# Graph attention with residual LayerNorm: how banks are opened, where the mean row is split, and how the last unit is ordered

**Profiler page.** How to read it: one execution, slowest core, us unless ns; L and a number is a source line. 1 busy time by engine, 2 the same in 40 slices (tenths; PEclk the granted TensorE clock), 3 DMA queues, 4 the chain that set the end, 5 groups by cost and what they waited for, 6 DMA issues and landing times.

```text
span 217.7 us, 9389 instructions; the slowest of 8 cores (208.4 to 217.7 us)
## 1 busy us (share of the span) xinstructions
PE 177.0 (81%) x4327; PEld 165.8 (76%) x4327; DVE 170.4 (78%) x269; ACT 147.8 (68%) x181; POOL 29.6 (14%) x29
## 2 busy tenths in 40 slices
PE   7067695979695999999948399999999999999600
PEld 2066594969684899899848298999999899899600
DVE  0121479999999999999999943999999897590672
ACT  2154479963999999999938990199699789110031
POOL 2154565850000000000000000000310000000030
PEclk9859969699996799999996979999999999999985
DMA  5699959985899900000899920200004200000005
GB/s 66 104 240 314 371 119 225 268 355 177 258 212 341 325 28 3 3 3 6 205 306 206 337 114 5 99 3 6 3 5 131 68 6 3 3 5 6 3 0 193
DMA packets 11607, 27.90 MB, mean 128 GB/s; under 512 B 880, under 2 KB 5552, under 8 KB 11568
## 3 DMA queue, kind: packets, MB, share of 16 engines
q1 hardware_dynamic: 11568, 27.30, 43.3%
HBM read 25.17 MB, written 2.13 MB: 125 GB/s over the span
## 4 chain that ended last, share of the span: by engine, by line
PE 65%; DVE 12%; DMA 7%; issue 7%; SPq 4%; ACT 1%; POOL 1%; POOLq 0%; DVEq 0%
PE banks L1045 58%; DMA adj_in<-adjT 7%; DVE adj_code L584 5%; PE banks L1023 3%; SPq L305 2%; DVE neg L620 2%; DVE pos L614 2%; PE banks L1002 2%; SPq L327 1%; ACT sign L475 1%; DVE scaled L643 1%; PE banks L1017 1%; PE banks L991 1%; POOL rstd L403 1%; POOLq L72 0%
## 5 line engine op out<-in xcount | busy, mean ns | idle before, releaser
L1045 PE MATMUL banks<-val_rows,neg 128*128 128x65 f16 x2048 | 111.6, 197 | 10.0 <-issue 10.0
L475 ACT ACTIVATE sign<-s_bc,big_d 128x1024 fp8e4<-128x1024 f32 x113 | 119.0, 1134 | 0.0
L1045 PE MATMUL banks<-val_rows,pos 128*128 128x65 f16 x2048 | 111.0, 197 | 6.4 <-DVE neg L620 6.0
L1045 PEld LDWEIGHTS banks<-val_rows,neg 128*128 128x128 fp8e4 x2048 | 86.2, 100 | 10.5 <-issue 10.5
L1045 PEld LDWEIGHTS banks<-val_rows,pos 128*128 128x128 fp8e4 x2048 | 85.9, 100 | 8.9 <-issue 8.9
L614 DVE TENSOR_TENSOR pos<-sign,adj_code 128x1024 int32<-128x1024 int32 x32 | 40.7, 1271 | 0.8 <-issue 0.5
L620 DVE SCALAR_TENSOR_TENSOR neg<-sign,adj_code 128x1024 int32<-128x1024 int32 x32 | 39.5, 1236 | 0.0
L584 DVE TENSOR_SCALAR adj_code<-adj_in 128x1024 uint8<-128x1024 int32 x32 | 22.6, 751 | 11.6 <-DMA adj_in<-adjT 11.6
L403 POOL TENSOR_TENSOR rstd<-var_eps,minus_half 128x4 f32<-128x4 f32 (+1 forms) x3 | 4.8, 1593 | 161.0 <-DVE var_eps L808 161.0
L495 ACT ACTIVATE expo<-head 128x512 f32<-128x512 f32 x7 | 4.4, 626 | 25.0 <-DVE head L679 25.0
L982 PE MATMUL banks<-w_aug,xT_sb 128*128 128x136 f32 x64 | 9.4, 312 | 8.4 <-DVE w_aug L708 6.9
(11 more groups left out here) (93 smaller groups left out, 122.9 us busy)
## 6 DMA issues: line engine op xcount, KB each, us to landing
adj_in<-adjT SPq DMA_DIRECT2D x32, 512.0 KB, 10.8
s_bc<-s_rows SPq DMA_DIRECT2D x7, 512.0 KB, 8.7
xT_sb<-xT SPq DMA_DIRECT2D x4, 512.0 KB, 12.0
xT_sb<-x SPq DMA_DIRECT2D x2, 1024.0 KB, 13.1
out<-xT_sb SPq DMA_DIRECT2D x4, 256.0 KB, 2.7
out<-xT_sb SPq DMA_DIRECT2D x2, 512.0 KB, 3.3
w_aug<-w SPq DMA_DIRECT2D x1, 256.0 KB, 2.9
neg<-a_src SPq DMA_DIRECT2D x1, 128.0 KB, 5.6
```

What stands on the lines that cost most here:

```text
L475: a = act.activation(sign[:, m % SRING, i, :].bitcast(F8), s_bc[:, u % SBR, :], ACT.Relu, bias=big_d[:, h, CJ * c + i:CJ * c + i + 1], sca ...
L1045: i = pe.matmul(slot_of(u, it, g), mask[:, m % RING, k, it * P:(it + 1) * P].bitcast(F8), val_rows[:, u % H, g, j, lo:lo + C], start=False ...
```

**Old kernel.**

| what | value |
|---|---|
| time, median of 3 runs | 223.72 us (223.41 to 226.13) |
| profiled execution, span of its slowest core | 217.7 us |
| spans of the 8 cores | 208.4 to 217.7 us |
| granted TensorE clock, mean by core | 0.912 to 0.934 |
| TensorE products busy | 177.0 us (81%) |
| VectorE busy | 170.4 us (78%) |
| ScalarE busy | 147.8 us (68%) |
| GpSimd busy | 29.6 us (14%) |
| share of the chain that ended last | PE 65%, DVE 12%, DMA 7%, issue 7% |

**Task.**

```python
Wh = (X @ W).reshape(B, N, H, F)                      # B 8, N 2048, H 4, F 64
e = leaky_relu(e_src[:, :, None, :] + e_dst[:, None, :, :], 0.2)
e = where(adj > 0, e, -1e9)
alpha = softmax(e, axis=2)
out = layernorm(x + elu(einsum('bijh,bjhf->bihf', alpha, Wh)))
```

**Change tried.** Three things. First, the clearing products go: the first product of a bank carries `start=True` instead. Second, the three parts of the mean row lie on partitions 0, 32 and 64 of one tile, against a tile of ones that is zero on all other rows, so that one product of 65 rows per bank adds all three; the split into parts is done by GpSimd in six operations instead of by VectorE in five. Third, the last unit is summed not chunk by chunk over all eight tiles, but in three groups of tiles (0 to 3, 4 to 6, and 7 alone, in banks of the other set), each over all four chunks; the end works on these three groups, with ScalarE normalizing seven tiles in place of five and VectorE one in place of three. The widened waits on `consts_made` are not shown.

```diff
@@ -113,10 +113,10 @@
         x_mean = sb("x_mean", [P, 2, DC], F32)
         fold = sb("fold", [P, H, C], F32)
         ones = sb("ones", [P, P], F32)
-        fold_part = sb("fold_part", [P, 3, H, C], BF16)
+        fold_part = sb("fold_part", [P, H, C], BF16)
+        fold_mid = sb("fold_mid", [P, H, C], BF16)
         fold_rest = sb("fold_rest", [P, 2, H, C], F32)
-        one_row = sb("one_row", [P, P], BF16)
-        zeros = sb("zeros", [P, SLOTS * C], F16)
+        one_rows = sb("one_rows", [P, P], BF16)
         id32 = sb("id32", [P, P], F32)
 
         row = sb("row", [P, 2, NI, C], F32)
@@ -160,6 +160,8 @@
         sT_turned = aux[0:H * NJ, 0, 0:P]
 
         def bank_of(u, it, g):
+            if u == NU - 1 and it == NI - 1:
+                return 2 * g
             return UNIT_BANKS * (u % 2) + 2 * g + it // SLOTS
 
         def slot_of(u, it, g):
@@ -167,7 +169,8 @@
             return banks[:, bank_of(u, it, g), first:first + C]
 
         def bank_sums(u, lo, hi, g):
-            return banks[:, bank_of(u, lo, g), 0:(hi - lo) * C].rearrange("p (t c) -> p t c", c=C)
+            first = lo % SLOTS * C
+            return banks[:, bank_of(u, lo, g), first:first + (hi - lo) * C].rearrange("p (t c) -> p t c", c=C)
 
         def unit_sums(u, g):
             first = bank_of(u, 0, g)
@@ -252,8 +255,9 @@
         VECTOR_PIECES = 1
         SCALAR_HIGHS = VPIECES
 
-        END = [(t, t + SLOTS) for t in range(0, NI, SLOTS)]
-        END_SCALAR = NI - 3
+        END = [(0, SLOTS), (SLOTS, NI - 1), (NI - 1, NI)]
+        END_SCALAR = NI - 1
+        FOLD_ROWS = 65
         NFACTOR = 5
         XWIDTHS = [XB >> (i + 1) for i in range(3)]
         NXSUM = NX - 1 + len(XWIDTHS)
@@ -408,9 +412,11 @@
             pool.memset(fold[:, :, F:C], TINY).then_inc(fold_made, 1)
             pool.memset(minus_half[:, :], -0.5).then_inc(consts_made, 1)
             pool.memset(half_power[:, :], 0.5).then_inc(consts_made, 1)
-            pool.memset(one_row[:, :], 1.0).then_inc(consts_made, 1)
-            pool.memset(zeros[:, :], 0.0).then_inc(consts_made, 1)
-            pool.wait_ge(consts_made, 6)
+            pool.memset(one_rows[:, :], 0.0).then_inc(consts_made, 1)
+            for i in range(3):
+                pool.wait_ge(consts_made, 5 + i)
+                pool.memset(one_rows[32 * i:32 * i + 1, :], 1.0).then_inc(consts_made, 1)
+            pool.wait_ge(consts_made, 8)
             pool.affine_select(out=id32[:, :], in_=id32[:, :], compare_op=ALU.not_equal, fill=1.0, base=0,
                                pattern=[[-1, P]], channel_multiplier=1).then_inc(ident_made, 1)
 
@@ -432,6 +438,23 @@
                 pool.wait_ge(xsum_steps, NX - 1 + i)
                 pool.tensor_tensor(x_sum[:, :, 0:n], x_sum[:, :, 0:n], x_sum[:, :, n:2 * n], ALU.add
                                    ).then_inc(xsum_steps, 1)
+
+            pool.wait_ge(fold_made, 2)
+            pool.tensor_scalar(fold_part[:, :, :], fold[:, :, :], 1.0, None, ALU.mult).then_inc(fold_split, 1)
+            pool.wait_ge(fold_split, 1)
+            pool.tensor_tensor(fold_rest[:, 0, :, :], fold[:, :, :], fold_part[:, :, :], ALU.subtract
+                               ).then_inc(fold_split, 1)
+            pool.wait_ge(fold_split, 2)
+            pool.tensor_scalar(fold_mid[:, :, :], fold_rest[:, 0, :, :], 1.0, None, ALU.mult).then_inc(fold_split, 1)
+            pool.wait_ge(fold_split, 3)
+            pool.tensor_tensor(fold_rest[:, 1, :, :], fold_rest[:, 0, :, :], fold_mid[:, :, :], ALU.subtract
+                               ).then_inc(fold_split, 1)
+            pool.wait_ge(fold_split, 4)
+            pool.tensor_scalar(fold_part[32:33, :, :], fold_mid[32:33, :, :], 1.0, None, ALU.mult
+                               ).then_inc(fold_split, 1)
+            pool.wait_ge(fold_split, 5)
+            pool.tensor_scalar(fold_part[64:65, :, :], fold_rest[64:65, 1, :, :], 1.0, None, ALU.mult
+                               ).then_inc(fold_split, 1)
 
             norm_rstd(0, 0, NI)
             for g, (lo, hi) in enumerate(END):
@@ -572,8 +595,9 @@
 
             for g in range(len(END)):
                 end_exp(g)
-            for t in range(END_SCALAR):
-                end_norm(t, t // SLOTS)
+            for g, (lo, hi) in enumerate(END):
+                for t in range(lo, min(hi, END_SCALAR)):
+                    end_norm(t, g)
 
         @block.vector
         def _(dve):
@@ -783,16 +807,6 @@
             dve.wait_ge(mean_made, 1)
             dve.tensor_tensor(fold[:, :, 0:F], aux[:, 1, 0:D].rearrange("p (h f) -> p h f", f=F),
                               w_inv[:, :].unsqueeze(2).to_broadcast([P, H, F]), ALU.mult).then_inc(fold_made, 1)
-            dve.wait_ge(fold_made, 2)
-            for i in range(3):
-                rest = fold[:, :, :] if i == 0 else fold_rest[:, i - 1, :, :]
-                if i:
-                    dve.wait_ge(fold_split, 2 * i)
-                dve.tensor_scalar(fold_part[:, i, :, :], rest, 1.0, None, ALU.mult).then_inc(fold_split, 1)
-                if i < 2:
-                    dve.wait_ge(fold_split, 2 * i + 1)
-                    dve.tensor_tensor(fold_rest[:, i, :, :], rest, fold_part[:, i, :, :], ALU.subtract
-                                      ).then_inc(fold_split, 1)
 
             EARLY = (H - 2) * F
 
@@ -870,7 +884,7 @@
 
             def end_lift(g):
                 lo, hi = END[g]
-                dve.wait_ge(sums_added, NI * (M - 1) + hi)
+                dve.wait_ge(sums_added, NI * (M - NCH) + hi)
                 dve.tensor_tensor(row[:, U % 2, lo:hi, :], bank_sums(U, lo, hi, 0),
                                   lift[:, H - 1, NI + lo:NI + hi].unsqueeze(2).to_broadcast([P, hi - lo, C]),
                                   ALU.mult).then_inc(sums_lifted, 1)
@@ -955,25 +969,35 @@
             end_recip(0)
             end_recip_w(0)
             end_head(0)
-            end_lift(1)
-            end_join(1)
             end_add_exp(0)
-            end_recip(1)
             end_add_head(0)
-            end_recip_w(1)
-            end_head(1)
             end_stats(0)
             end_moments(0)
             end_var(0)
+            end_lift(1)
+            end_join(1)
+            end_shift(0)
+            end_recip(1)
+            end_recip_w(1)
+            end_head(1)
             end_add_exp(1)
             end_add_head(1)
             end_stats(1)
-            end_shift(0)
             end_moments(1)
             end_var(1)
+            end_lift(2)
+            end_join(2)
+            end_recip(2)
+            end_recip_w(2)
+            end_head(2)
             end_shift(1)
-            for t in range(END_SCALAR, NI):
-                norm_out(NI + t)
+            end_add_exp(2)
+            end_add_head(2)
+            end_stats(2)
+            end_moments(2)
+            end_var(2)
+            dve.wait_ge(rstd_made, 4)
+            norm_out(NI + NI - 1)
 
         @block.tensor
         def _(pe):
@@ -1013,28 +1037,22 @@
                 if c == NCH // 2:
                     wait_values(pe, u % H, 1)
 
-            def clear(u, b):
-                pe.matmul(banks[:, UNIT_BANKS * (u % 2) + b, 0:SLOTS * C], zeros[:, 0:P], zeros[:, :],
-                          start=True, stop=False, skip_group_check=True)
-
-            def add_fold(u, part, start):
-
-                for i in range(3):
-                    m = pe.matmul(bank_sums(u, part * SLOTS, (part + 1) * SLOTS, 1), one_row[0:1, :],
-                                  fold_part[0:1, i, u % H, :].unsqueeze(1).to_broadcast([1, SLOTS, C]),
-                                  start=start and i == 0, stop=False, skip_group_check=True)
-                return m
+            def add_fold(u, lo, hi, start):
+
+                return pe.matmul(bank_sums(u, lo, hi, 1), one_rows[0:FOLD_ROWS, :],
+                                 fold_part[0:FOLD_ROWS, u % H, :].unsqueeze(1).to_broadcast([FOLD_ROWS, hi - lo, C]),
+                                 start=start, stop=False, skip_group_check=True)
 
             def open_unit(u):
                 if u >= 2:
 
                     pe.wait_ge(rows_made, u - 1)
-                for part in range(2):
-                    clear(u, part)
-                    if u:
-                        add_fold(u, part, True)
-                    else:
-                        clear(u, 2 + part)
+                if u:
+                    for lo in range(0, NI, SLOTS):
+                        add_fold(u, lo, min(lo + SLOTS, NI - (u == NU - 1)), True)
+
+            def first_alone(u, it):
+                return u == NU - 1 and it == NI - 1
 
             def add_sums(m, it):
                 u, c = m // NCH, m % NCH
@@ -1042,10 +1060,12 @@
                     for k in range(CJ):
                         j = CJ * c + k
                         for lo in (0, C):
+
+                            opens = j == 0 and lo == 0 and (it % SLOTS == 0 or first_alone(u, it)) and (g == 0 or u == 0)
```

(33 more changed lines are left out.)

**Effect.** New time over old: 0.9614, so faster.

The changed kernel takes 216.49 us (median of 4 runs, 215.06 to 222.54) against 223.56 us for the kernel before on the same chip (222.87 to 226.13). The ratio is 0.9614, 95% interval 0.949 to 0.9738: faster. The profiled execution took 215.53 us, its slowest core 213.7 us, the others 200.7 to 212.9 us.

A forecast was written before the change was run, and what follows sets the result against it. From about 134 us on TensorE was taken to bound the kernel. 223.7 less 5.3 (openings) and 1.2 (end), the split counted zero, gave 217.2; 0.3 added for absorbed gains: 217.5 us, between 214.0 and 221.0.

The forecast's parts named there:

- Openings, 0.9 us a unit, 5.3 in sum: TensorE between chain units: two 260-column products replace clearing and one-row products (1.21 us), 0.9 us less in units 2 to 7.
- Stalls of unit 3 may take back the gains of units 2 and 3: TensorE stalls inside unit 3's chunks, one of 3.58 us, beside heavy transfers: a shorter program shifts them, possibly absorbing gains.
- The end, 1.2 us: Behind TensorE's last product: ScalarE's last tile at 6.8 us replaces 8.4 (VectorE's end before), one more store: 1.2 us less.
- the term for the stores: At the kernel's end: one more store to issue, included in the 1.2 us gain forecast there.
- The split, counted as zero: At 60 to 66 us: VectorE sheds 1.8 us, GpSimd takes 6 to 9, unit 1 starts 2 to 3 later; net zero.
- a stall of 2 us right behind: Right behind the start of unit 1's products: this stall and the wait for masks take up their 2 to 3 us delay.
- The strongest way to the other side, 224.5 us: Whole kernel: GpSimd's 9 us split holds TensorE at low clock, two stalls grow 1 us each, tail gives nothing: 224.5 us.

**Why the prediction was right, and where a step missed.**

The direction and the sum held: 217.5 us was forecast, 216.49 measured, a gain of 7.1 us where 6.2 was expected. The main cause of the outcome is the shorter opening between units on a TensorE that waits for nothing: units 2, 4, 5 and 6 each take 16.74 us in place of 17.82, and with the old openings put back in the changed kernel they take 17.82 again. The whole kernel then stands at 0.9953 (0.9869 to 1.0037) of the kernel before; that time holds a longer unit 3 as well (27.0 us), so the size of this gain, 5.1 us, is taken from the units. The second cause is the end: 10.26 us behind the last product in place of 12.53, and 12.53 again with the old end put back. That the sum came so close is in part luck: the openings gave more per unit than forecast and nothing in unit 3, and the end gave 1.1 us more than its term.

Point by point:

- **Openings, 0.9 us a unit, 5.3 in sum.** Right in mechanism, slightly small per unit: two products of the mean row take 0.23 us where 0.30 was put, and the 512 products behind them 0.1 less, so a unit gives 1.08. The last unit gives 0.8, as 0.26 go to its third group. The sum came to 5.1 us, since unit 3 gave nothing.
- **Stalls of unit 3 may take back the gains of units 2 and 3.** Half held. Unit 2 kept its gain on every core. Unit 3 did not (24.7 us before, 24.9 after, in the median of the cores). The prediction saw stalls 128 products apart beside heavy transfers but not what they are: TensorE's next 16 KB of instructions come by a transfer of their own, and beside those of the adjacency it lands late; TensorE went on 1.2 to 1.6 us after it had, in all 38 such stalls of the traces before and after. With those loads cut to an eighth, unit 3 takes 16.74 us on all cores. Not all of the 8 us are standstill: behind a stall the granted clock was 0.56 for some 4 us, and 128 products took 5.70 us in place of 4.13. That the shorter opening only brings TensorE earlier to a block that has not landed is argued from this, and not shown by itself; what such waits cost is a matter of the transfers' timing (21.7 to 27.9 us from core to core), so no more can be said of the single microsecond.
- **The end, 1.2 us.** This step was mis-sized: it gave 2.3. The part on the engines was right (ScalarE's last tile 6.8 us behind TensorE was forecast, 6.87 measured; before, VectorE's last tile came at 8.38). What failed is the term for the stores, one more to issue, counted as a cost of 0.4 us. The issue did cost 0.47, but the sum left out that the last stores land sooner: 2.7 us after issue for three tiles and 2.5 for one, where the last four tiles took 3.7. So from the last normalization to the end of the span it takes 3.4 us in place of 4.2. The two stores of four tiles were also under way together before; whether that or their size made the difference was not tried.
- **The split, counted as zero.** GpSimd's six operations took 9.05 us, the top of the forecast 6 to 9. Unit 1 started 3.9 us later behind the mean row, where 2 to 3 were forecast, and took 3.2 us less from there, so that the net in the median was +0.4 us up to unit 2. With the split on VectorE again TensorE started unit 1 4.2 us earlier, and then lost 3 us in stalls inside that unit. So the wait for GpSimd stood in place of most of the stalls, as the prediction had it ("a stall of 2 us right behind" takes the later start up), and the relief of VectorE by 1.8 us earned nothing: with the split back, the run from the mean row to the end took 148.4 us against 149.3.
- **The strongest way to the other side, 224.5 us: GpSimd takes 9 us and TensorE gets a low clock, two stalls grow by 1 us each, the end gives nothing.** The first two came about: TensorE stood still from 67.8 to 73.6 us for GpSimd on the slowest core, and the granted clock was 0.50 until 79.2 us. What was wrong is their price. The total of 224.5 leaves about 4 us for them, and they cost 0.4 us against the kernel before and about 1 us against the kernel with the split back on VectorE, as the kernel before had stalls and a low clock in unit 1 as well (0.51 from 66.8 to 73.7 us on its slowest core). The others did not come about: the stalls did not grow in the median, and the end gave 2.3 us.

The Trainium skill, "Runtime: NRT & Kernel Launch", section "Instruction fetch mechanics", says that a sequencer fetches its program in blocks of 16 KB, 256 instructions, by a transfer queue of its own. The trace agrees with the size (blocks of 16,384 bytes; stalls 128 products and 128 weight loads apart). The same section of the Trainium skill calls the cost "mostly hidden"; here there is no stall over 0.5 us at a block where transfers are quiet, but one of up to 5.3 us where they are busy, and the measurement decides.

**What to carry to other kernels.**

Housekeeping products between stages are paid in full where TensorE runs without a wait: count them from the chain of waits at one stage boundary, and multiply by the stages that have no stall (four of six here gave their full 1.08 us). Where a stage has stalls for which no engine is named, look at the instruction blocks in the transfer view before counting on a gain there. When the end is split into finer groups, put work that is already ready ahead of the instruction that waits for the last group: that order alone took 2.0 us off the time behind the last product here, nearly as much as the grouping, though the times of the whole kernel are too wide to show it.

**What the runs showed of the hardware.**

- Large transfers delay the fetch of instructions. In the stretch where the adjacency of the second half is loaded, TensorE stood still for 0.6 to 5.3 us at block boundaries (38 times on the 16 cores of the traces before and after) and went on 1.2 to 1.6 us after the block had landed; with loads of 64 KB in place of 512 KB in that stretch there was no such stall.
- The granted clock fell in the wait for GpSimd. On the slowest core TensorE had stood still since 67.8 us; from 72.4 to 79.2 us the clock was 0.5 (1.2 of 2.4 GHz), and unit 1, with no stall in it, took 18.2 us in the median of the cores where undisturbed units took 16.5.
- GpSimd took 1.71 to 1.77 us for a one-input operation that writes bf16 from 260 elements per partition and 1.09 us for the two-input subtraction in float32 of the same size; VectorE took 0.30 and 0.43. On one partition the copy from bf16 took 1.71 us too, the one from float32 1.26. The Trainium skill, "GPSIMD Engine Reference", section "When to use GPSIMD", calls GpSimd about twice as slow as VectorE for two-input operations and "roughly line-rate" for one-input ones; here they took 2.5 and 5.7 times VectorE's time.
- A product over 65 rows that adds three bf16 parts cost 0.12 us for 260 columns, where three products over one row cost 0.44 (0.15 each): the 64 further rows of the contraction cost nothing that can be seen, the further products do.
